# A decoder layer on one core: four projections through the state-sum banks, attention moved by units, value sums on TensorE, feed-forward reordered

## The edit

The projections of tiles 2 to 5 (all three parts of a tile) are written to `p_y` before the first state sum; the first state sum waits for the last of them. Scores, softmax, weighted values and output projection of the four rows move to other units. The weighted values of the earlier rows are no longer added on GpSimd: `turn_o` accumulates them while it transposes, as products with the identity; `prod` has six slots for them and `o_sb` goes. The second half of the softplus is one operation. At the head the order of loads, table loads and copies changes, and TensorE starts with eight products of ones. In the feed-forward, gate and up projections, transpositions and scales of the first four tiles are reordered, `hid` and `qf` take other buffers, and the last tile is quantised and turned in two halves.

```diff
-        prod = sb("prod", [P, 4, 2 * E])
-        o_sb = sb("o_sb", [P, 2, 2 * E])
+        prod = sb("prod", [P, 6, 2 * E])
...
-        hid = cs
-        qf = state
+        hid = (cs[:, 2, :], cs[:, 0, :])
+        qf = (state[:, 2, :], state[:, 1, :])
...
+            pe.wait_ge(s_const, 1)
+            for k in range(8):
+                pe.matmul(p_t[:, cols(1)][:, 0:P], ones[:], ones[:], start=True, stop=True)
+
...
+            def qkv_tile(t):
+                qkv_piece(t, p_y[:, 0:BANK], 0, BANK)
+                qkv_piece(t, p_y[:, BANK:3 * E], BANK, 3 * E).then_inc(s_qkv, 1)
...
             def sum_state(i):
                 if i == 0:
-                    pe.wait_ge(s_soft, 2)
+                    pe.wait_ge(s_qkv_sb, 6)
...
+            def turn_o(l):
+                pe.wait_ge(s_pv, l)
+                for tt in range(2):
+                    for e in range(2):
+                        for m in range(l + 1):
+                            mm = pe.matmul(p_x[:, e * 2 * P + tt * P:e * 2 * P + (tt + 1) * P],
+                                           prod[:, VSLOT[l] + m, tt * E + e * P:tt * E + (e + 1) * P], ident[:],
+                                           start=(m == 0), stop=(m == l))
                 mm.then_inc(s_ot, 1)
...
-                if j >= 3:
+                if j == 4:
+                    sum_state(0)
+                if j >= 4:
                     sum_state(j - 3)
                 if j == 0:
-                    query_key(3)
+                    pe.wait_ge(s_soft, 2)
+                    qkv_tile(2)
                 if j == 1:
-                    value(3)
+                    pe.wait_ge(s_qkv_sb, 3)
+                    qkv_tile(3)
                 if j == 2:
-                    pe.wait_ge(s_qkp_sb, 2)
-                    turn_o(0)
+                    pe.wait_ge(s_qkv_sb, 4)
+                    pe.wait_ge(s_xt1, 16)
+                    qkv_tile(4)
                 if j == 3:
+                    pe.wait_ge(s_qkv_sb, 5)
+                    qkv_tile(5)
+                    turn_values()
+                if j == 4:
                     pe.wait_ge(s_u, 2)
                     pe.wait_ge(s_ot_sb, 1)
                     x_proj(1, p_x[0:PARTS * BC + DR])
...
+                if j == 17:
+                    pe.wait_ge(s_qkp_sb, 4)
+                    turn_o(2)
+                if j == 18:
+                    out_proj(2)
...
-                if j == 24:
+                if j == 26:
                     pe.wait_ge(s_x2, 2)
-                    turn_o(2)
-                if j == 25:
-                    out_proj(2)
-                if j == 28:
-                    pe.wait_ge(s_res1, 3)
+                    turn_o(3)
+                if j == 27:
+                    out_proj(3)
+                if j == 29:
+                    pe.wait_ge(s_res1, 4)
                     turn_x(0, p_x[:, 0:E])
                     turn_x(1, p_x[:, E:BANK])
-                if j == 29:
-                    pe.wait_ge(s_xqt, 1)
-                    turn_o(3)
-                if j == 30:
-                    out_proj(3)
...
+            up_mm(0)
+            pe.wait_ge(s_gate, 1)
+            gate_mm(1)
             sum_state(UNITS - 2)
             sum_state(UNITS - 1)
-            gate_up(1)
+            pe.wait_ge(s_hid, 1)
+            up_mm(1)
...
             gate_mm(4)
+            pe.wait_ge(s_hid, 4)
+            up_mm(4)
             down(1)
             turn(2)
...
# ScalarE
             act.wait_ge(s_conv, 6)
             act.activation(u[:, :, cols(0)], conv[:, :, cols(0)], ACT.Silu).then_inc(s_u, 1)
-            link(act.activation(a_neg[:], par_sb[:, :, DC + 3:], ACT.Exp))
-            link(act.activation(a_neg[:], a_neg[:], ACT.Copy, scale=-1.0))
-            dt_out(0, p_b[:, 2 * BANK:3 * BANK])
-            bc_out(0, p_b[:, 2 * BANK:3 * BANK])
+            act.activation(spare[:, 1:2], mhalf[:, 0:1], ACT.Softplus)
+            key_value_out(0, p_t[:, cols(1)])
+            dt_out(0, p_t[:, cols(0)])
+            high_out(0, p_t[:, cols(0)])
...
             decays(0)
-            qkv_out(2)
+            act.wait_ge(s_split, 1)
+            rows_out(0, p_t[:, cols(0)])
             decays(1)
-            query_key_out(3)
-            act.wait_ge(s_conv, 12)
-            act.activation(u[:, :, cols(1)], conv[:, :, cols(1)], ACT.Silu).then_inc(s_u, 1)
+            key_value_out(1, p_x)
             for i in range(2, UNITS):
                 decays(i)
                 if i == 2:
-                    value_out(3)
+                    qkv_out(2)
+                    act.wait_ge(s_conv, 12)
+                    act.activation(u[:, :, cols(1)], conv[:, :, cols(1)], ACT.Silu).then_inc(s_u, 1)
+                    qkv_out(3)
                 if i == 3:
+                    qkv_out(4)
+                if i == 4:
+                    qkv_out(5)
                     o_out(0)
...
# GpSimd
-                if i == 23:
-                    link(pool.tensor_tensor(prod[:, 0, :], prod[:, 0, :], prod[:, 1, :], ALU.add))
-                    pool.tensor_tensor(o_sb[:, 0, :], o_sb[:, 0, :], prod[:, 0, :], ALU.add).then_inc(s_pv, 1)
-                    centre(3)
-                if i == 25:
                     shares(3)
-                    pool.wait_ge(s_pv, 2)
-                    weighted(flat(0, 2), 3, 0, 2)
-                if i == 26:
-                    link(weighted(flat(2, 2), 3, 2, 2))
-                    root(5, 4, 2, nmr, s_nmr1)
+                    weighted(flat(VSLOT[3], 2), 3, 0, 2)
+                if i == 24:
+                    weighted(flat(VSLOT[3] + 2, 2), 3, 2, 2).then_inc(s_pv, 1)
...
# VectorE
                 if t < 2:
-                    dve.wait_ge(s_sum, UNITS - 1 + t)
-                dve.tensor_tensor(hid[:, k, :], gate[:, k, :], p_b[:, 0:2 * BANK], ALU.mult).then_inc(s_hid, 1)
+                    dve.wait_ge(s_sum, UNITS - 2 + t)
+                dve.tensor_tensor(hid[k], gate[:, k, :], p_b[:, 0:2 * BANK], ALU.mult).then_inc(s_hid, 1)
...
             for p in (2, 3):
                 residual2(p, p_t[:, cols(p % 2)])
+            moments2(2)
+            moments2(3)
             largest(1)
             quantised(1, -1)
-            moments2(2)
-            moments2(3)
+            token_scales(4, 2)
+            token_scales(6, 2)
+            ffn_scales(4, 4)
             products(2)
             largest(2)
             quantised(2, -1)
-            token_scales(4, 2)
-            token_scales(6, 2)
-            ffn_scales(4, 4)
```

More of the change, by code:

```diff
@@ L458, in turn, with turn_last, down @@
                 mm.then_inc(s_hqtp, 1)
-            def down(t):
+            def turn_last(q):
+                pe.wait_ge(s_hq_dve, q + 1)
+                dst = p_t[:, cols(1 - q)].bitcast(BF16)
+                for j in range(4 * q, 4 * q + 4):
+                    mm = pe.transpose(dst[:, j * P:(j + 1) * P], hq[:, 1, j * P:(j + 1) * P], ident_bf[:])
+                mm.then_inc(s_hqtp, 1)
+            def down(t, lo=0, hi=8):
                 k = t % 2
-                pe.wait_ge(s_hqt, t + 1)
+                pe.wait_ge(s_hqt, t + 1 + lo // 4)
                 if t >= 2:
                     pe.wait_ge(s_res3, t - 1)
-                for j in range(8):
+                for j in range(lo, hi):
                     mm = pe.matmul(p_y[:, k * BANK:k * BANK + E], hqt[:, k, j, :], wd[:, j, :],
                                    start=(j == 0), stop=(j == 7))
-                mm.then_inc(s_down, 1)
+                if hi == 8:
+                    mm.then_inc(s_down, 1)
             def gate_up(t):
@@ L505, in _ @@
             gate_mm(4)
+            pe.wait_ge(s_hid, 4)
+            up_mm(4)
             down(1)
             turn(2)
[L508 to L512, removed]
+            for t in range(5, NT):
+                gate_up(t)
                 turn(t - 2)
                 down(t - 3)
-            down(NT - 1)
+            turn(NT - 2)
+            down(NT - 3)
+            turn_last(0)
+            pe.wait_ge(s_hqt, NT - 1)
+            turn_last(1)
+            down(NT - 2)
+            down(NT - 1, 0, 4)
+            down(NT - 1, 4, 8)
         @block.scalar
@@ L560, in _ @@
             act.wait_ge(s_par, 16)
[L561 to L565, removed]
+            tap(0, 0)
+            tap(1, 0)
+            link(act.activation(a_neg[:], par_sb[:, :, DC + 3:], ACT.Exp))
+            link(act.activation(a_neg[:], a_neg[:], ACT.Copy, scale=-1.0))
@@ L674, in _ @@
                     act.activation(bc3[2 * BC:3 * BC, cols(1)], p_x[2 * BC:3 * BC], ACT.Copy).then_inc(s_mid, 1)
-                if i == 6:
-                    probs(1)
+                if i == 7:
                     act.wait_ge(s_rest, 2)
                     act.activation(bc3[2 * BC:3 * BC, cols(1)], p_x[2 * BC:3 * BC], ACT.Copy).then_inc(s_low, 1)
-                if i in (7, 8):
-                    softplus(i - 7, 1, p_x)
+                    probs(1)
+                if i in (8, 9):
+                    biased(i - 8)
```

(119 more changed lines are left out.)

222 lines of the change are left out of this document (109 added, 113 removed).

## The computation

```python
x = layernorm(x + attn(x))            # x: (4, 256, 256); causal over the 4 rows, 16 heads of 16
x = layernorm(x + ssm(ctx, z=x))      # selective scan: 256 channels, 16 states, 4 sequences of 256
x = layernorm(x + ffn(x))             # 256 -> 1024 -> 256, ternary weights, 8-bit activations

def attn(x):                          # L = 4 rows attend to rows 0..l, for each of 256 positions and 16 heads
    q, k, v = split(einsum('lne,fe->lnf', x, weight_qkv)); scores = q . k / 4, causal, softmax
    return einsum('lne,fe->lnf', softmax @ v, weight_out)

def ssm(ctx, z):
    u = silu(conv4(in_proj(ctx)));  dt_lo, Bm, Cm = split(x_proj(u));  delta = softplus(dt_proj(dt_lo) + bias)
    state = state * exp(delta * A) + delta * u * Bm      # for every step, channel and state n
    y = sum_n(state * Cm) + D * u;  return y * silu(z)

def ffn(x):                           # every product: clip(round(w / mean|w|)), round(x * 127 / max|x|)
    return qlinear(silu(qlinear(x, w_gate)) * qlinear(x, w_up), w_down)
```

## Where the time went without the edit

| | |
|---|---|
| measured, median of 3 (lowest to highest) | 222.65 us (220.67 to 222.78) |
| the profiled execution: time / span | 220.51 us / 218.4 us |
| VectorE (DVE) busy | 180.6 us (83%) |
| TensorE (PE) busy | 157.2 us (72%) |
| GpSimd (POOL) busy | 144.2 us (66%) |
| ScalarE (ACT) busy | 142.2 us (65%) |
| first scan starts / last scan ends | 23.28 / 165.15 us |
| one injection / one scan on DVE | 1.22 / 2.28 us |
| GpSimd's five additions of weighted values (L873, L901, L902, L914, L916) | 1.27, 1.27, 1.26, 2.36, 1.27 us |
| mean granted TensorE clock | 0.904 of full |

### Profiler output for the unedited kernel

One profiled execution on the slowest core, in us unless ns is written; L12 is line 12 of the kernel. 1 busy time (PEld: TensorE's weight loads), 2 busy tenths in 40 slices (PEclk: granted clock), 3 DMA queues, 4 the chain that ended last, 5 costly groups with the idle time before them and its releaser, 6 DMA issues.

```text
span 218.4 us, 1870 instructions
## 1 busy us (share of the span) xinstructions
PE 157.2 (72%) x524; PEld 75.6 (35%) x524; DVE 180.6 (83%) x223; ACT 142.2 (65%) x188; POOL 144.2 (66%) x138
## 2 busy tenths in 40 slices
PE   1989559997896999579539349527699737698560
PEld 0324333332453434225214035203354414355250
DVE  0797799999999999889999949984575997649994
ACT  6579992979993999997222345455415477756860
POOL 6000169568949789999799995799854244227762
PEclk9999966999999999889996959985799995879998
DMA  6999431213123112222211211111000000000102
GB/s 168 315 432 385 148 96 48 98 48 99 56 59 86 48 56 81 56 48 70 77 48 48 48 48 48 48 48 50 0 0 0 3 0 0 0 2 27 48 24 96
DMA packets 7977, 16.70 MB, mean 76 GB/s; under 512 B 1016, under 2 KB 2304, under 8 KB 7456
## 3 DMA queue, kind: packets, MB, share of 16 engines
q1 hardware_dynamic: 7968, 16.59, 22.7%
HBM read 15.47 MB, written 1.11 MB: 76 GB/s over the span
## 4 chain that ended last, share of the span: by engine, by line
DVE 41%; POOL 16%; PE 15%; issue 14%; ACT 11%; DMA 1%; POOLq 0%; DVEq 0%; SPq 0%; ACTq 0%
DVE state L1014 17%; DVE p_b L1006 5%; PE p_y L309 5%; POOL cs L823 5%; DVE hmax L1161 3%; DVE cs L1156 3%; ACT wraw L606 3%; ACT decay L585 2%; DVE delta L981 2%; POOL prod L800 2%; POOL wraw L830 2%; PE p_b L363 2%; DVE bn L1037 2%; PE p_y L466 2%; PE p_g L331 2%
## 5 line engine op out<-in xcount | busy, mean ns | idle before, releaser
L823 POOL TENSOR_TENSOR cs<-state,c_ring 128x1024 f32<-128x1024 f32 (+1 forms) x32 | 74.9, 2339 | 41.7 <-DMA c_ring<-bc_dram 21.5
L1014 DVE TENSOR_TENSOR_SCAN state<-decay,p_b 128x1024 f32<-128x1024 f32 x32 | 72.9, 2279 | 1.7 <-ACT decay L585 1.7
L309 PE MATMUL p_y<-cs,ident 128*128 128x512 f32 x128 | 68.4, 662 | 1.7 <-DVE y L1064 1.7
L585 ACT ACTIVATE decay<-delta,a_neg 128x510 f32<-128x510 f32 x64 | 42.4, 710 | 15.0 <-DVE state L1014 14.9
L1006 DVE TENSOR_TENSOR p_b<-du,p_g 128x1024 f32<-128x1024 f32 x32 | 39.1, 1223 | 11.4 <-PE p_g L290 10.0
L309 PEld LDWEIGHTS p_y<-cs,ident 128*128 128x128 f32 x128 | 27.5, 215 | 25.1 <-issue 20.1
L290 PE MATMUL p_g<-bc,sel 96*128 96x512 bf16 x32 | 13.5, 420 | 13.1 <-DVE p_b L1006 13.0
L242 PE MATMUL p_g<-wqkv_sb,xt_sb 128*128 128x512 f32 (+1 forms) x40 | 15.3, 505 | 3.0 <-ACT qkv L537 2.6
L1156 DVE TENSOR_TENSOR cs<-u,p_b 128x1024 f32<-128x1024 f32 x8 | 9.7, 1213 | 8.0 <-PE p_b L363 5.8
L723 ACT ACTIVATE u<-p_g,gscale 128x1024 f32<-128x1024 f32 x8 | 8.9, 1108 | 10.2 <-PE p_g L356 10.2
L925 POOL TENSOR_SCALAR wraw<-state 128x1024 bf16<-128x1024 f32 x7 | 7.3, 1043 | 12.0 <-ACT state L730 12.0
(11 more groups left out here) (159 smaller groups left out, 269.0 us busy)
## 6 DMA issues: line engine op xcount, KB each, us to landing
c_ring<-bc_dram SPq DMA_DIRECT2D x32, 256.0 KB, 3.1
xt_sb<-xt SPq DMA_DIRECT2D x2, 512.0 KB, 7.4
x_sb<-x SPq DMA_DIRECT2D x1, 1024.0 KB, 8.7
wraw<-wgate SPq DMA_DIRECT2D x1, 1024.0 KB, 10.5
wraw<-wup SPq DMA_DIRECT2D x1, 1024.0 KB, 12.4
wraw<-wdown SPq DMA_DIRECT2D x1, 1024.0 KB, 14.2
out<-decay SPq DMA_DIRECT2D x8, 128.0 KB, 1.9
wqkv_sb<-wqkv SPq DMA_DIRECT2D x1, 768.0 KB, 6.5
```

The source lines that it names most:

```text
L309: mm = pe.matmul(p_y[:, cols(h)], ident[:], cs[:, i % CSLOTS, cols(h)], start=(n == 0), stop=(n == DS - 1))
L585: ins = act.activation(decay[:, k, h, :, 1:S], delta[:, h, cols(c)].rearrange("p (b s) -> p b s", b=2)[:, :, 1:S], ACT.Exp, scale=a_neg[:, ...
L823: pool.tensor_tensor(cs[:, k, 0:n * BANK].rearrange("p (h t) -> p h t", h=n), state[:, b, 0:n * BANK].rearrange("p (h t) -> p h t", h=n), ...
L1014: dve.tensor_tensor_scan(state[:, i % STATES, :], decay[:, i % 2].rearrange("p h b s -> p (h b s)"), inj(i), 0.0, ALU.mult, ALU.add).then_ ...
```

## A guess before measuring

VectorE was taken to set the order from first to last scan, idling for TensorE, which waits for GpSimd. From 222.65 us, 9 us (units) and 6.5 us (feed-forward) were subtracted, head zero: about 207 us, range 202 to 213 us.

## Measured

The edit saved 4.5% of the run time.

The changed kernel took 211.74 us, the median of four runs (210.75 to 212.43), beside 221.66 us for the kernel before in four runs (220.64 to 222.78). The ratio is 0.9548, with a 95% interval of 0.9469 to 0.9627. The profiled execution took 210.75 us.

The account below looks back on a forecast made before the run.

Parts of the forecast that it names:

- the units: First to last scan: additions moved to TensorE and earlier scores, sums and output projections return 8 to 10 us of VectorE's idle time.
- the head: Before the loop: first scan may start about 2 us earlier, but TensorE is already busy there; counted as zero.
- the third term: Feed-forward behind the last scan: earlier token scales, released buffer, new order and halved last tile give 6 to 7 us.
- 12.6 us of idle time: Between first and last scan: VectorE's claimed idle time, about 12.6 us, of which 8 to 10 us was expected back.
- three large waits for TensorE: In the units: VectorE waits 3.15, 3.58 and 2.62 us because TensorE sits at transpositions whose operands GpSimd has not finished.
- The three waits of VectorE that were to go: Feed-forward: waits of 2.22, 1.92 and 3.89 us should mostly go, with one wait of about 1 us in return.
- the halved last tile: Tail of the feed-forward: halving the last tile saves about 1 us, counted within the 6 to 7 us.
- The other side: Head projections hold units 4 to 8 and GpSimd's first products, loop 8 us late, feed-forward gains nothing: 224 us; slower 0.02.

## Review

### Why the prediction was right in its range and wrong in one of its terms

The prediction was 207 us, with 202 to 213 us as its range and faster as its direction; 211.74 us was measured. It summed three terms: 9 us from the units, nothing from the head, 6.5 us from the feed-forward. The span of the profiled execution shrank by 9.5 us instead of 15.5 us: the units gave 8.07 us, the head -0.26 us, the feed-forward 1.69 us. So 4.8 of the 6.0 us that are missing are the third term. That the time is only 4.7 us above the forecast is in part luck: the forecast started from 222.65 us, the median of three runs before, and with a fourth run that median is 221.66 us.

**What bounds the units.** The prediction said that VectorE sets their pace, and that its idle time comes from TensorE, which works in order and stands at transpositions for which GpSimd is late. The measured outcome comes mainly from there: of the 9.5 us that the span lost, 8.07 us lie between the scan of unit 7 and the end of the last scan (114.25 to 106.18 us), with VectorE as busy in both (100.1 and 100.0 us). The rows of before agree with the reading: TensorE stood idle for 6.64, 5.56 and 2.17 us at transpositions whose operand GpSimd had not finished. The prediction's 12.6 us of idle time are the waits behind unit 7 alone; from the first scan to the end of the last VectorE was not busy for 15.1 us.

**Why that stage is shorter.** The main cause is that five additions, 7.4 us of GpSimd, left the path between the weighted values and the output projection. With this part of the change alone the kernel took 215.52 us, beside 221.09 us, and the stage 4.96 us less; with the additions put back into the changed kernel it took 215.67 us, beside 211.74 us, and the stage 4.73 us more. The rest of the change is worth 3.1 to 3.3 us in the same stage; that this is the move of projections and attention to earlier units is likely, but no run has that move alone. The prediction's 8 to 10 us for both fits; it had not said how they share. TensorE's clock has a part in what the additions cost: behind the 6.64 us of idle time the transposition and the next row took 1.09 and 0.63 us, where the same instructions take 0.63 and 0.38 us at other places of that trace, so that about 0.7 us of the wait of 3.15 us is the slower clock (an estimate from these rows). One of the prediction's readings was too simple: of VectorE's three large waits for TensorE, 3.15, 3.58 and 2.62 us, only the first goes away with the additions. The one of 2.62 us stayed at 3.14 us, since the accumulation takes TensorE 3.7 us for the last of the four rows. And the one of 3.58 us, behind the rounding of tokens on GpSimd, stayed at 3.46 us with the additions gone: it fell only with the earlier units, and in the changed kernel no wait after unit 17 is over 1.4 us.

**The head.** The prediction expected the first scan about 2 us earlier and counted it as zero, because TensorE had no room for two more projections there. The scan did start 2.47 us earlier, and unit 7 started 0.26 us later than before; in between VectorE waited 3.82 us for TensorE's rows, and TensorE was busy 28.05 of 30.35 us. The size was right, the reason weaker than it looked. It was that TensorE was busy 13.92 of 15 us between 30 and 45 us; but those were 31 instructions at a granted clock of 0.79, and the changed kernel ran 41 there in 14.07 us at 1.00. A busy share at a low clock does not say how much room there is. That the added projections are the cause of the new waits was not shown: with TensorE's work of two of them left out, the kernel took 211.21 us, the same, while TensorE's granted clock fell to 0.65 behind the freed idle time and the sums that follow took 5.86 instead of 3.70 us.

**The feed-forward, the term that failed.** The prediction gave it 6 to 7 us; it gave 1.69 us (53.25 to 51.56 us). The three waits of VectorE that were to go, 2.22 us ahead of the first products, 1.92 and 3.89 us ahead of those of tiles 3 and 4, 8.03 us in all, did go. The error was in what comes back. The prediction allowed one wait of about 1 us; the trace has 2.47 and 0.38 us ahead of the token scales, and 1.66 and 1.38 us ahead of the products of tiles 4 and 5, 5.89 us. Two places in the order, which the change had left as they were, make most of these.

- The moments of the second half now come before the maximum of tile 1 on VectorE. But GpSimd's next instruction is the output scale of tile 1, which waits for that maximum, and the inverse roots stand behind it. They started at 168.46 us, 1.6 us after the moments. With the roots ahead of the output scale the token scales' first wait fell from 2.47 to 0.67 us, and the span from 208.9 to 207.5 us (210.67 us measured).
- On TensorE the transpositions of the rounded tokens stand behind the up projection of tile 3, which waits for products that now come later, behind the token scales. With the transpositions put ahead as well, the wait before tile 4 went and the span was 205.0 us (208.54 us measured, on another chip; by the ratios alone, 0.9527 and 0.9515 with overlapping intervals, the two kernels can't be told apart). Of the 2.5 us of span that this took off, 0.83 us is the gate projection of tile 4, which ran at a granted clock of 1.00 instead of 0.50.

With both moves the feed-forward takes 47.69 us, 5.56 us less than before. So, by these profiles, most of the prediction's third term was there to be had, and two in-order positions held it back, in part through TensorE's clock. Both positions could have been read from the program.

Last, the halved last tile was to give about 1 us. From the products of tile 7 to the end it takes 13.18 us, beside 13.00 us before. The first half is rounded 4.11 us behind the start of those products, beside 4.41 us for the whole tile before, but the down projection of tile 6 now stands behind both transpositions on TensorE (5.86 us, beside 5.62 us), and VectorE takes the residuals in order, so that the last residual is no earlier (8.31 us, beside 8.09 us).

**The other side.** The prediction saw 224 us if the projections at the head held the rows and GpSimd's first products by 8 us. The rows were held, by 3.82 us, but since the first scan started 2.47 us earlier, unit 7 started only 0.26 us later. GpSimd waited 3.45 us for the first sum, but no row of VectorE from the first scan to unit 7 waits for GpSimd.

### What to carry to other kernels

When an engine that works in order waits for another, look at what stands ahead of the awaited instruction in the other engine's queue, not only at when its operands are ready: moments moved ahead of a maximum could bring the roots that use them no earlier here, as long as these stood behind a scale that needs the maximum. Before a gain of several removed waits is summed, walk through each engine's new order once and write down which instruction would wait next; here 8.03 us of waits went and 5.89 us came. Read a busy share beside the granted clock. Additions between two steps of which the second is a transposition or a product can be left to its accumulation: done alone, this took 7.4 us off GpSimd for 4.3 us more of TensorE in the units (82.70 to 87.02 us busy), and 5.0 us off the path.

### What the runs showed of the hardware that was not expected

Work taken off TensorE gave no time back, and behind it the engine ran slower. With projections of 5.70 us at the head cut down to 1.65 us it stood idle for 2.31 us ahead of the second, and its next float32 products of 128x128 by 128x512 took 1061 ns in the median, where the changed kernel's take 592 ns at the same place. Between 34 and 38 us the granted clock was 0.50 of full, the lower of its two levels (1.2 and 2.4 GHz), and 1.00 in the changed kernel. The same is seen in the feed-forward of the changed kernel: the up projection of tile 3, behind 7.60 us of idle time, took 1.89 us at a granted clock of 0.50, and the same four products took 1.03 us at 1.00 in the tile after.

```profile
175.84 1.89 PE L372 MATMUL p_b<-wq,qkv 128*128 128x512 bf16 x4 [7.60 <-DVE cs L1207]
...
180.65 1.03 PE L372 MATMUL p_b<-wq,qkv 128*128 128x512 bf16 x4
```

The Trainium skill says in "TensorE: Matmul & The Clock Gate", Part 1, that the throttled clock is the engine's default state and that activity releases it; these rows agree. It also says, in "PSUM — Partial Sum Buffer", section "Engine vs sequencer instructions", that the queues of ScalarE, VectorE and GpSimd are strictly first in, first out; the roots that started at 168.46 us, directly behind the output scale of 168.32 us, agree.
